# A graph attention kernel: queries expanded two steps earlier, destinations compared in the second step of a chunk

**Trace summary.** How to read it: one execution, slowest core, us unless ns; L and a number is a source line. 1 busy time by engine, 2 the same in 40 slices (tenths; PEclk the granted TensorE clock), 3 DMA queues, 4 the chain that set the end, 5 groups by cost and what they waited for, 6 DMA issues and landing times. The chain is left out here.

```text
span 1338.8 us, 22649 instructions
## 1 busy us (share of the span) xinstructions
PE 1162.8 (87%) x6837; PEld 918.7 (69%) x6837; DVE 1065.1 (80%) x2561; ACT 797.8 (60%) x2506; POOL 930.0 (69%) x875
## 2 busy tenths in 40 slices
PE   7989877777777777777778899999999999999998
PEld 3545555555554455455545788998989999999898
DVE  7848999999999899898998799968766655556555
ACT  1266988886868768786775456655433344434442
POOL 3267677777777777777772587877854766767764
PEclk9999999999999999999999899999999999999999
DMA  7488877787887777777743011010000000000002
GB/s 231 145 251 262 267 227 227 224 235 222 233 234 219 233 224 233 228 225 231 220 139 102 17 55 37 29 46 8 17 17 9 24 9 17 24 1 17 1 13 84
DMA packets 74078, 175.29 MB, mean 131 GB/s; under 512 B 11516, under 2 KB 36667, under 8 KB 73961
## 3 DMA queue, kind: packets, MB, share of 16 engines
q0 software_dynamic: 37632, 124.28, 32.5%
q1 hardware_dynamic: 34657, 48.25, 11.1%
q10 hardware_dynamic: 1672, 1.33, 0.3%
HBM read 159.91 MB, written 13.91 MB: 130 GB/s over the span
## 5 line engine op out<-in xcount | busy, mean ns | idle before, releaser
L696 POOL DMA_INDIRECT ring<-kv_rows,k_srcI x464 | 471.5, 1016 | 161.8 <-issue 128.0
L763 ACT ACTIVATE ring<-ring 128x64 f32<-128x64 f32 x1800 | 435.8, 336 | 0.9
L1334 POOL TENSOR_TENSOR wm<-k_gf,wm 128x512 fp32r<-128x512 f32 (+2 forms) x224 | 260.0, 1165 | 139.8 <-DVE wm L1843 139.8
L1437 ACT ACTIVATE k_gf<-psF,k_scT 128x512 f32<-128x512 f32 (+2 forms) x224 | 162.1, 725 | 250.2 <-PE psF L1612 235.6
L1843 DVE CAST wm<-k_gf 128x512 fp32r<-128x512 f32 (+2 forms) x224 | 162.1, 731 | 150.7 <-ACT k_gf L1437 150.6
L827 PE MATMUL psA<-ring,oh 128*128 128x260 f32 x912 | 242.8, 390 | 4.8 <-DVE k_acc L1038 3.9
L795 PE MATMUL psQ<-k_q,ohT 128*128 x1392 | 197.1, 277 | 27.6 <-DVE ohT L897 27.2
L1004 DVE TENSOR_TENSOR prod<-psQ,ring 128x512 f32<-128x512 f32 x232 | 157.2, 678 | 38.0 <-DMA ring<-kv_rows,k_srcI 37.7
L827 PEld LDWEIGHTS psA<-ring,oh 128*128 128x128 f32 x912 | 157.7, 193 | 24.9 <-ACT ring L763 4.3
L795 PEld LDWEIGHTS psQ<-k_q,ohT 128*128 128x128 bf16 x1392 | 119.2, 98 | 65.2 <-issue 37.1
L1044 DVE TENSOR_REDUCE alpha<-prod 128x8 f32<-128x512 f32 x232 | 155.7, 671 | 0.2
(11 more groups left out here) (289 smaller groups left out, 2537.6 us busy)
## 6 DMA issues: line engine op xcount, KB each, us to landing
ohT<-step_destinations SPq DMA_DIRECT2D x29, 512.0 KB, 5.7
ring<-kv_rows,k_srcI POOLq DMA_INDIRECT x464, 3.9
kv_rows<-kvst SPq DMA_DIRECT2D x25, 260.0 KB, 2.2
we<-in_L_ffn_W SPq DMA_DIRECT2D x16, 256.0 KB, 2.7
residual<-qst SPq DMA_DIRECT2D x25, 128.0 KB, 3.5
xs<-in_x SPq DMA_DIRECT2D x2, 1024.0 KB, 8.9
resin<-residual SPq DMA_DIRECT2D x4, 512.0 KB, 4.6
we<-in_L_ffn_Wo SPq DMA_DIRECT2D x8, 256.0 KB, 2.9
```

Of the source, the lines that this page charges most:

```text
L696: nc.gpsimd.indirect_dma_start(out=ring[:, LT * (j % CP) + k, j // CP:j // CP + 2, :].rearrange("p t e -> p (t e)"), out_offset=None, in_= ...
L763: last = nc.scalar.activation(row[:, 0:D], row[:, 0:D], ACT.Copy, scale=row[:, D:HW_])
L1334: nc.gpsimd.tensor_tensor(low[:, i % 2, m, 0:w], gf[:, n % 4, 0:w], high[:, i % 2, m, 0:w], ALU.subtract).then_inc(s_gl, 1)
L1437: nc.scalar.activation(gf[:, n % 4, 0:cols(g)], ps, ACT.Relu, bias=bias, scale=scale).then_inc(s_ev, 1)
```

**Old kernel.**

| | before |
|---|---|
| median of 3 runs | 1336.44 us (1336.37 to 1338.37) |
| profiled execution: its time / span | 1340.4 us / 1338.8 us |
| VectorE busy, of the span | 1065.1 us (80%) |
| GpSimd busy, of the span | 930.0 us (69%) |
| TensorE busy, of the span | 1162.8 us (87%) |
| ScalarE busy, of the span | 797.8 us (60%) |
| 400 to 450 us: VectorE, GpSimd, TensorE busy | 45.10, 38.57, 36.34 us |
| granted TensorE clock, mean | 0.991 |

**Task.**

```
q = (x @ Wq + bq).reshape(n, H, D); k, v likewise      # H = 4, D = 64
alpha = jnp.sum(q[dst] * k[src], axis=-1) / jnp.sqrt(D)
m = segment_max(alpha, dst)
ex = jnp.exp(alpha - m[dst])
denom = segment_sum(ex, dst)
out = segment_sum(ex / (denom[dst] + 1e-16) * v[src], dst)
```

**Change tried.** A constant `AHEAD = 2` is added. Before its loop TensorE expands steps 0 and 1; in each step of the loop it then expands the step two ahead. VectorE's `build` for the next chunk moves from the seventh step of a chunk (`jj == 6`) to the second (`jj == 1`).

```
+AHEAD = 2
...
             for t in range(QEARLY):
                 project(t)
 
+            for n in range(AHEAD):
+                expand(0, n, True)
+
             def at(i, j, fresh):
 
-                if live(i, j, fresh):
-                    expand(i, j, fresh)
+                ahead = RING * i + j + AHEAD
+                if ahead < STEPS:
+                    expand(ahead // RING, ahead % RING, ahead < RING)
                 if fresh and QEARLY + j < NB:
                     project(QEARLY + j)
...
                 if now:
                     maximum(i, j, 1)
-                if jj == 6 and live(i, j, fresh, -CP):
+                if jj == 1 and live(i, j, fresh, -CP):
                     build(2 * i + (q + 1) // 2, cc + 1, (q + 1) % CR)
```

**Predicted.** The prediction took GpSimd's gather issue to pace the edge stage, with TensorE's and VectorE's waits worth 0 us; 1336.4 + 1.5 (start) - 0.5 (fewer stretched gathers) = 1337.4 us, range 1332 to 1343 us with 8 chances in 10.

**Effect.** About level: a run takes 0.44% more time than it did.

The changed kernel takes 1343.39 us (median of 13 runs, 1342.74 to 1348.93); the kernel before, beside it, 1338.06 us (13 runs, 1334.75 to 1343.31). The ratio is 1.0044, with a 95% interval of 1.0031 to 1.0058: slower by 4.1 to 7.8 us. The profiled execution took 1344.98 us, with a span of 1343.4 us and a mean granted TensorE clock of 0.983 (0.991 before).

The account below looks back on a forecast made before the run.

Parts of the forecast that it names:

- GpSimd's gathers pace the stage: Edge stage, about 155 to 690 us: 464 gathers of 1016 ns, each with 0.30 us issue time, make 611 us.
- TensorE's wait for the compared destinations: Edge stage, 230 to 680 us: 23.0 us of TensorE waiting, off the path; removing it is worth 0 us.
- I count 1.5 us: Start, fourth chunk's fetch: 1.5 us wait plus 0.9 us compare while the ring is full, some perhaps hidden; 1.5 us counted.
- The sum: Whole kernel: 1336.4 us before, plus 1.5 us at the start, less 0.5 us for gathers, gives 1337.4 us.
- The way to slower that the prediction named: Both early fetches stall fully (5 us), one gather in each of 29 chunks stretches 0.1 us more: 1344 us.
- 0.5 us less because the compare may stretch fewer gathers: GpSimd's gathers: the moved compare may stretch fewer of them, counted as about 0.5 us saved.
- the range's end of 1343 us: Whole kernel's time: upper end of the predicted 1332 to 1343 us, given 8 chances in 10.

Follow-up runs that it names:

- the two nearest forms: Changed kernel with the compare in the sixth step, two ahead: 1381.84 us (1.0319); with queries expanded one ahead, compare in the seventh: 1378.55 us (1.0333).
- The halves: Changed kernel with first three chunks as before: 1343.48 us (1.0077); with the change in the first three chunks only: 1336.64 us (1.0023).

**Why the prediction was wrong.**

The main cause of the 5.9 us (1.0044 of 1338 us; 5.3 us by the two medians): the change makes GpSimd, whose gathers set the pace of the edge stage, spend 6.2 us more on them (639.5 against 633.3 us, busy and idle), and its last gather starts 6.3 us later. Behind that gather nothing is lost. What brings this about is, as far as the runs show, the compare out of its old place. Moved alone, with TensorE expanding where it did before, it made the kernel 13.8 us slower (1352.65 against 1338.87 us, ratio 1.0094, 1.0079 to 1.0109), and the gathers of that run took 486.1 us where those of the kernel before took 471.5 us, with no more idle time between them. Beside that run, expanding two steps ahead takes back over half of the loss (1.0044 against 1.0094).

The moved compare costs GpSimd time in two ways. It comes ahead of its fetch in the first chunks, and GpSimd stands; and it changes how VectorE's operations meet the gathers, which then take longer. In the pair of traces the first way is the larger: 4.4 us of idle time against 1.8 us, and 5.4 of the 6.3 us are lost before the 81st of 464 gathers. The times of the runs lean to the second: with the fetches issued sooner, so that no compare waited, the ratio was still 1.0035 (1.0021 to 1.0049); with the change in the first three chunks only, the kernel was 2.7 us slower (1.0023, interval 1.0003 to 1.0044); with the first three chunks as before and the change in the rest, it lost more (1.0077, 1.0051 to 1.0103), and these two, side by side, were 6.8 us apart.

Point by point:

- That GpSimd's gathers pace the stage, and that TensorE's wait for the compared destinations (27.2 us in the trace of before) is worth nothing: right. The wait is gone, VectorE waits for gathered rows 43.5 us in place of 37.7 us, and no time was won.
- "I count 1.5 us" for the start: the first term that failed, mis-sized. The sum had one stalled fetch, the fourth chunk's. The third chunk's was missed, though it works alike: it was issued at 112.77 us, the compare in its new place came to it at about 118 us, and VectorE waited 2.59 us; then 1.45 us for the fourth chunk's. GpSimd's idle time over its gathers rose by 4.4 us, from 161.8 to 166.2 us. With the change in the first three chunks only, the time rose by 2.7 us. The way to slower that the prediction named had both fetches stall in full (5 us) and gathers stretched by 0.1 us a chunk (2.9 us): the right two causes, both priced above the 4.4 and 1.8 us of the traces. That its 1344 us came out is partly luck, since it starts from a time of before that was 1.6 us too low.
- "0.5 us less because the compare may stretch fewer gathers": the second term that failed. Gathers took 1.8 us more in the pair of traces, so the sign of the term was wrong, though what it says of the compare itself came true: sorted by the VectorE operation ahead of whose end a gather's excess ends, the compare's share fell from 12.7 to 9.9 us. What was left out are the one-hots that VectorE makes for TensorE's sums. They stay where they were in the program, but come at other moments against the gathers, and their share rose from 16.6 to 21.5 us. The size was off too: priced at 0.1 to 0.2 us a chunk at most, it came to half a microsecond a chunk with the compare moved alone (14.6 us over 29 chunks).
- The sum forecast 1.0 us more than before; 5.3 us were measured by the medians. With 4.4 and 1.8 us in place of 1.5 and -0.5 us it would have been 6.2 us. The kernel before measured 1338.06 us beside the changed one and not the 1336.4 us that the sum starts from; this difference of over 1.6 us, which has nothing to do with the change, is more than the 0.4 us by which the median lies above the range's end of 1343 us.

How a compare can cost GpSimd time, in the traces: a gather of the kernel before takes 0.94 or 0.95 us, but 1.27, 1.47 or more when it starts near one of two VectorE operations, the compare (0.73 us) and the one-hot for the sums (0.40 us). After the 144th gather there are 71 gathers in the trace of before that took over 0.04 us too long, and 79 in that of the changed kernel. For each of them, its start plus what it took over 0.945 us lies 0.12 to 0.16 us ahead of the end of one of these two. With the compare alone in the second step, one gather took 1.96 us: it had begun 0.08 us before a one-hot, the compare followed at once, and it ended 0.82 us after the compare. The compare costs nothing to VectorE, which has time to spare, but it costs GpSimd, which hasn't.

The Trainium skill ("SBUF — State Buffer", section "SBUF: two separate sides") says that VectorE and GpSimd share a pair of ports as an exclusive lock, and that a GpSimd-issued DMA is held up while VectorE runs certain operations, since its descriptors can't be written. The stretched gathers agree with this: 1.96 us against 0.95 us. The page also says that whichever of the two starts first keeps the pair for its whole instruction. In the case above it was the gather that started first, and the gather that was stretched, while the one-hot took its usual 0.39 us; here the measurement decides. No run shows the ports themselves, nor at which moment a gather needs them.

How much longer the gathers take would then depend on when VectorE's operations come against them, and this changes with where VectorE last waited for rows. In the kernel before 26.3 of the 37.7 us of such waits stand ahead of a chunk's first step, with the compare moved alone 43.4 of 54.1 us. In the changed kernel 31.7 of 43.5 us stand ahead of the seventh step. That this is how expanding ahead took back part of the 13.8 us is argued from the traces, not shown by a run: expanding ahead could not be run with the compare in its old place without TensorE waiting for it (43 and 44.6 us slower in the two nearest forms).

Open is the split between the two ways. The pair of traces is one execution of each kernel, and those of the kernel before lie up to 10.5 us apart on one chip and 14.8 us on the other. The halves, run on a chip where the kernel before took 1333.93 us, give the larger share to the later chunks, and their losses add up to more (12.3 us) than that of the whole (5.3 us by the medians, on another chip). With the two waits removed by sooner fetches, the time went to 1.0035, with the compare in the fifth step in all chunks to 1.0033 and in the first three only to 1.0036: none of these is told apart from 1.0044. So with the expansion two ahead it isn't shown that the second step is a worse place than the fifth, and a cost of expanding ahead by itself, present in all of these runs, isn't excluded.

**What to carry to other kernels.**

Where one engine paces a stage by issuing gathers, price a moved VectorE operation by what it does to that engine's instruction, not by VectorE's own spare time, and count in the operations that stay in place but shift in time: look at how the durations of the paced instruction scatter (0.94 to 1.6 us here), and at which operation's end the long ones are released. Check each consumer that is moved forward against its producer in the first rounds too, where transfers are issued late: no compare waited for its fetch in the steady part, and at the start one waited 2.6 us. And when an engine's work is moved ahead in program order, whatever stands behind its new wait comes late with it: two kernels in which TensorE waited some 3 us a chunk for the compare, ahead of a chain piece that VectorE needed, were 43 and 44.6 us slower.

**What the runs showed of the hardware that I had not expected.**

Two VectorE operations in a row, a one-hot of 0.39 us and a compare of 0.74 us, held a gather for 1.0 us, although the gather had started first. The same code can meet the gathers otherwise: the kernel with the change in the first three chunks only runs as the kernel before from the fourth on, but its 65th to 144th gather took 79.0 us, against 82.7 us in the trace of before, on another chip. The kernel before scatters more from run to run (17 runs, 1327.03 to 1341.82 us on one chip) than the kernel with the change from the fourth chunk on did beside it (6 runs, 1342.01 to 1344.70 us); why wasn't looked into.
